# Two attention output projections, from fp32 operands to fp16 high and low parts

**Profile.** One profiled execution on the slowest core, in us unless ns is written; L12 is line 12 of the kernel. 1 busy time (PEld: TensorE's weight loads), 2 busy tenths in 40 slices (PEclk: granted clock), 3 DMA queues, 4 the chain that ended last, 5 costly groups with the idle time before them and its releaser, 6 DMA issues. The chain is left out here.

```text
span 446.4 us, 14661 instructions; the slowest of 8 cores (438.6 to 446.4 us)
## 1 busy us (share of the span) xinstructions
PE 402.1 (90%) x5856; PEld 292.8 (66%) x5856; DVE 356.1 (80%) x965; ACT 295.4 (66%) x597; POOL 141.5 (32%) x259
## 2 busy tenths in 40 slices
PE   6779999998999977789999999999999999998893
PEld 6457676676677865556767776777777777665362
DVE  3579999999974243687999999999999999998481
ACT  2668878789797657554676767676677767763022
POOL 3022322423211432013145325532543354234401
PEclk9699999999999999998999999999999999999699
DMA  7962131331222110000011011001100100000000
GB/s 158 306 205 28 13 73 15 66 69 15 33 54 26 38 40 14 22 25 26 2 37 37 2 38 37 14 25 37 37 14 26 37 13 2 13 14 13 1 13 24
DMA packets 42599, 18.58 MB, mean 42 GB/s; under 512 B 34082, under 2 KB 40482, under 8 KB 42404
## 3 DMA queue, kind: packets, MB, share of 16 engines
q1 hardware_dynamic: 42532, 17.64, 16.2%
HBM read 13.44 MB, written 4.19 MB: 40 GB/s over the span
## 5 line engine op out<-in xcount | busy, mean ns | idle before, releaser
L128 DVE TENSOR_REDUCE mx<-scores 128x8 bf16<-128x1024 f32 x64 | 75.9, 1210 | 1.4 <-PE scores L104 1.3
L104 PE MATMUL scores<-wgu,xqt 128*128 128x352 f16 x384 | 67.2, 313 | 0.0
L110 ACT ACTIVATE e<-scores 128x1024 f32<-128x1024 f32 x64 | 62.4, 1037 | 3.6 <-PE scores L104 2.7
L110 ACT ACTIVATE q<-work,qk_scale 128x256 f16<-128x256 f32 x96 | 41.9, 473 | 14.4 <-PE work L104 14.4
L104 PEld LDWEIGHTS scores<-wgu,xqt 128*128 128x128 f16 x384 | 35.8, 98 | 15.9
L134 POOL TENSOR_TENSOR var_f<-mv_f,eps 128x1 f32<-128x1 f32 x16 | 3.9, 246 | 122.8 <-DVE mv_f L113 122.8
L110 ACT ACTIVATE scores<-bias_kq 128x1024 f32<-128x1024 f32 x32 | 32.8, 1024 | 13.8 <-DVE mx L128 13.7
L110 ACT ACTIVATE hqt<-work 128x384 f16<-128x384 f32 x64 | 27.8, 487 | 14.9 <-PE work L104 14.9
L104 PE MATMUL work<-e,v 128*32 128x128 f32 x1024 | 36.5, 277 | 0.7 <-ACT e L110 0.7
L104 PE MATMUL work<-wdn,hqt 128*128 128x256 f16 x288 | 36.3, 273 | 0.0
L122 DVE SCALAR_TENSOR_TENSOR hh<-th,scores 128x352 f32<-128x352 f32 x32 | 16.7, 521 | 20.3 <-ACT th L110 20.3
(11 more groups left out here) (157 smaller groups left out, 1001.3 us busy)
## 6 DMA issues: line engine op xcount, KB each, us to landing
wraw<-w_ffn SPq DMA_DIRECT2D x3, 768.0 KB, 13.3
x_o<-x SPq DMA_DIRECT2D x16, 128.0 KB, 2.3
ctx_dram<-ctx SPq DMA_DIRECT2D x16, 128.0 KB, 3.3
wraw<-ctxt SPq DMA_DIRECT2D x4, 512.0 KB, 5.0
att<-ctx_dram SPq DMA_DIRECT2D x16, 128.0 KB, 2.1
out<-y_sb SPq DMA_DIRECT2D x16, 128.0 KB, 1.7
xt_a<-xt SPq DMA_DIRECT2D x3, 512.0 KB, 15.0
wcross<-w_cross SPq DMA_DIRECT2D x1, 1024.0 KB, 18.9
```

Of the source, the lines that this page charges most:

```text
L104: return self.carry(self.engine.matmul(*args, **kwargs))
L110: return self.carry(self.engine.activation(*args, **kwargs))
L128: return self.carry(self.engine.tensor_reduce(*args, **kwargs))
```

**Old kernel.**

- median time: 446.03 us (445.58 to 446.25, 3 runs)
- profiled execution: its own time: 447.92 us
- profiled execution: span of the slowest core: 446.4 us
- cores' spans: 438.6 to 446.4 us
- PE busy over the span: 402.1 us (90%)
- DVE busy: 356.1 us (80%)
- ACT busy: 295.4 us (66%)
- POOL busy: 141.5 us (32%)
- 316.10 to 331.20 us, one step of the second loop: PE, DVE, ACT busy of 15.10: 14.80, 14.15, 10.81 us

**Reference program.**

```python
def _L0_attn_ref(x, Wq, bq, Wk, bk, Wv, bv, Wo, bo, et_gate, is_gate, time_bias):
    ...
    attn = jax.nn.softmax(scores, axis=-1)
    context = jnp.matmul(attn, V)
    context = context.transpose(0, 2, 1, 3, 4).reshape(Bb, Tt, D)
    return context @ Wo.T + bo

def _L0_xattn_ref(xq, xkv, Wq, Wkv, Wout, bout):
    ...
    x = jnp.einsum('bhxy,byhd->bxhd', att, v).reshape(B, SQ, H)
    return x @ Wout.T + bout
...
x = _layernorm(x + _L0_attn_ref(x, ...))
x = _layernorm(x + _L0_xattn_ref(x, ctx_1024, ...))
x = _layernorm(x + _L0_ffn_ref(x, ...))
```

**Modification.** The weights of both output projections are scaled by 16 and split into two fp16 parts, as the other weights already are, in the first loop. Each projection becomes its bias product and six fp16 products in place of the fp32 ones. For the self-attention rows (`o`) ScalarE makes the high part, TensorE subtracts it in PSUM through the negated identity, and ScalarE copies the rest; the projection itself is issued later in TensorE's order, behind the transposition of the cross context and the last part of the query projection. For the cross-attention rows (`n`) ScalarE makes the high part and VectorE subtracts it. The residuals take off the scale.

```diff
-            t.cn = sb("cn_" + n, [P, KC, P])
+            t.cn = sb("cn_" + n, [P, 2, KC, P], F16)
...
             def by_token_biased(to, lhs, w, bias):
                 pe.matmul(to[:, 0:D], ones[:, :], bias, start=True, stop=False)
-                for c in range(KC):
-                    ins = pe.matmul(to[:, 0:D], lhs[:, c, :], w[:, c, :], start=False, stop=(c == KC - 1))
+                for n, (x_part, w_part) in enumerate(PARTS):
+                    for c in range(KC):
+                        ins = pe.matmul(to[:, 0:D], lhs[:, x_part, c, :], w[:, w_part, 3, c, :], start=False,
+                                        stop=(n == len(PARTS) - 1 and c == KC - 1))
...
                     project_query(0)
                     project_query(1)
                 if o is not None:
+                    pe.wait_ge(s["cn_high_o"], o + 1)
+                    take_off(bank[1], flat(no.cn[:, 0, :, :])).then_inc(s["cn_rest_o"], 1)
+                if ga is not None:
+                    pe.wait_ge(s["xt_high_c"], ga + 1)
+                    take_off(scores[:, 2, :], flat(xqt16[:, 0, :, :])).then_inc(s["xt_rest_c"], 1)
+                if cx is not None:
+                    pe.wait_ge(s["ct_b"], cx + 1)
+                    turn(bank[2], a.ct, 4).then_inc(s["tok_b"], 1)
+                if sc is not None:
+                    pe.wait_ge(s["xt_b"], sc + 1)
+                    project_query(2).then_inc(s["q_ps_b"], 1)
+                if o is not None:
                     if o == 0:
                         keys_values("turned")
                     pe.wait_ge(s["cn_o"], o + 1)
-                    by_token_biased(bank[1], no.cn, wself[:, 3, :, :], out_bias[:, 0, :]).then_inc(s["wo_o"], 1)
+                    by_token_biased(bank[1], no.cn, wself16, out_bias[:, 0, :]).then_inc(s["wo_o"], 1)
...
-                if ga is not None:
-                    pe.wait_ge(s["xt_high_c"], ga + 1)
-                    take_off(scores[:, 2, :], flat(xqt16[:, 0, :, :])).then_inc(s["xt_rest_c"], 1)
-                if cx is not None:
-                    pe.wait_ge(s["ct_b"], cx + 1)
-                    turn(bank[2], a.ct, 4).then_inc(s["tok_b"], 1)
-                if sc is not None:
-                    pe.wait_ge(s["xt_b"], sc + 1)
-                    project_query(2).then_inc(s["q_ps_b"], 1)
...
                 if cx is not None:
                     pe.wait_ge(s["cn_n"], cx + 1)
-                    by_token_biased(bank[2], nb.cn, wcross[:, 3, :, :], out_bias[:, 1, :]).then_inc(s["wo_n"], 1)
+                    by_token_biased(bank[2], nb.cn, wcross16, out_bias[:, 1, :]).then_inc(s["wo_n"], 1)
...
+                if o is not None:
+                    act.wait_ge(s["cn_rest_o"], o + 1)
+                    act.activation(flat(no.cn[:, 1, :, :]), bank[1][:, 0:D], ACT.Copy).then_inc(s["cn_o"], 1)
                 if ga is not None:
                     act.wait_ge(s["xt_rest_c"], ga + 1)
                     copy_part(1).then_inc(s["xt_c"], 1)
...
+            def low_normalised(t, n, src, tile):
+                dve.wait_ge(s["cn_high_" + n], tile + 1)
+                dve.tensor_tensor(flat(t.cn[:, 1, :, :]), src[:, 0:D], flat(t.cn[:, 0, :, :]), ALU.subtract)\
+                   .then_inc(s["cn_" + n], 1)
...
                     stats(no, "o", halves_o)
                     if o == 0:
                         low_keys_of_mem(range(9, 10))
+                if cx is not None:
+                    low_normalised(nb, "n", bank[2], cx)
                 if ga is not None:
                     dve.wait_ge(s["h0"], ga + 1)
                     round_h[0].maxima(hh[:, 0, :])
```

More of the change, by code:

```diff
@@ L69 @@
     "mt_ps_a mt_a score_a0 score_a1 exp_a0 exp_a1 pv_a ct_a tok_a ctxn_a ctx_out0 ctx_out1 "
-    "x_in0 x_in1 att_in0 att_in1 cn_ps_o cn_o wo_o stat_o rstd_o shift_o x1 xt_ps_b xt_high_b xt_rest_b xt_b sums_done "
+    "x_in0 x_in1 att_in0 att_in1 cn_ps_o cn_high_o cn_rest_o cn_o wo_o stat_o rstd_o shift_o x1 xt_ps_b xt_high_b xt_rest_b xt_b sums_done "
     "mem_in0 mem_in1 mem_in2 mem_in3 mem_high mem_split kv_ps kv_high k_low q_ps_b q_b q_rest_b q_low_b v_b max_ps_b0 max_ps_b1 max_b0 max_b1 mt_ps_b mt_b "
-    "score_b0 score_b1 exp_b0 exp_b1 pv_b ct_b tok_b ctxn_b cn_ps_n cn_n wo_n stat_n rstd_n "
+    "score_b0 score_b1 exp_b0 exp_b1 pv_b ct_b tok_b ctxn_b cn_ps_n cn_high_n cn_n wo_n stat_n rstd_n "
     "x2_norm xq_c xt_ps_c xt_high_c xt_rest_c xt_c gate0 up0 gate1 up1 tanh0 tanh1 h0 h1 rnd0 rnd1 hf0 hf1 "
@@ L158, in build @@
         wcross = sb("wcross", [P, 4, KC, D])
-        wself16 = sb("wself16", [P, 2, 3, KC, D], F16)
-        wcross16 = sb("wcross16", [P, 2, 3, KC, D], F16)
+        wself16 = sb("wself16", [P, 2, 4, KC, D], F16)
+        wcross16 = sb("wcross16", [P, 2, 4, KC, D], F16)
         wraw = sb("wraw", [P, PIECES, PIECE])
@@ L542, in _ @@
             pe.wait_ge(s["sums_done"], 1)
+            pe.wait_ge(s["w_split"], 3 + 4 + 1)
             keys_values("attention")
@@ L592, in _ @@
                     pe.wait_ge(s["att_in" + str(o % 2)], 16 * (o // 2 + 1))
-                    turn(bank[1], att[:, o % 2, :], KC).then_inc(s["cn_ps_o"], 1)
+                    turn_whole(bank[1], att[:, o % 2, :], KC).then_inc(s["cn_ps_o"], 1)
                 if sc is not None:
@@ L617, in _ @@
                 if o is not None:
-                    if o == 0:
-                        keys_values("turned")
-                    pe.wait_ge(s["cn_o"], o + 1)
-                    by_token_biased(bank[1], no.cn, wself[:, 3, :, :], out_bias[:, 0, :]).then_inc(s["wo_o"], 1)
-                    if o == 0:
-                        keys_values("first norm")
-                        keys_values("first x1")
+                    pe.wait_ge(s["cn_high_o"], o + 1)
+                    take_off(bank[1], flat(no.cn[:, 0, :, :])).then_inc(s["cn_rest_o"], 1)
                 if ga is not None:
@@ L633, in _ @@
                     project_query(2).then_inc(s["q_ps_b"], 1)
+                if o is not None:
+                    if o == 0:
+                        keys_values("turned")
+                    pe.wait_ge(s["cn_o"], o + 1)
+                    by_token_biased(bank[1], no.cn, wself16, out_bias[:, 0, :]).then_inc(s["wo_o"], 1)
+                    if o == 0:
+                        keys_values("first norm")
+                        keys_values("first x1")
                 if cx is None and dn is not None:
@@ L808, in _ @@
                     high_of_x(i + 2)
-                if 0 <= i - FIRST_CROSS < 3:
+                if 0 <= i - FIRST_CROSS < 4:
                     act.wait_ge(s["wcross_in"], 16)
                     high_weights(wcross16, wcross, i - FIRST_CROSS, 1)
+                if i - FIRST_CROSS == 4:
+                    high_weights(wself16, wself, 3, 1)
                 if 0 <= i - FIRST_CROSS - 3 < 2:
@@ L851, in copy_normalised @@
                     at_least(act, "wo_" + n, tile)
-                    act.activation(flat(t.cn[:, :, :]), src[:, 0:D], ACT.Copy).then_inc(s["cn_" + n], 1)
+                    act.activation(flat(t.cn[:, 0, :, :]), src[:, 0:D], ACT.Copy).then_inc(s["cn_high_" + n], 1)
                 if sc is not None:
@@ L861, in _ @@
                         copy_keys_values("turned")
-                        copy_keys_values("first norm")
                 if sc is not None:
@@ L873, in _ @@
                     act.activation(a.ct[:, :], bank[2], ACT.Copy).then_inc(s["ct_b"], 1)
+                if o is not None:
+                    act.wait_ge(s["cn_rest_o"], o + 1)
+                    act.activation(flat(no.cn[:, 1, :, :]), bank[1][:, 0:D], ACT.Copy).then_inc(s["cn_o"], 1)
+                    if o == 0:
+                        copy_keys_values("first norm")
                 if ga is not None:
@@ L1165, in _ @@
                     out_rows = small_sb[:, SMALL["bo"].start:SMALL["bout"].stop]
-                    dve.tensor_copy(flat(out_bias)[high, :], out_rows[high, :])
-                    link(dve.tensor_copy(out_high[low, :], out_rows[low, :]))
-                    dve.tensor_tensor(flat(out_bias)[low, :], out_rows[low, :], out_high[low, :], ALU.subtract)\
+                    dve.tensor_scalar(flat(out_bias)[high, :], out_rows[high, :], W_SCALE, None, ALU.mult)
+                    link(dve.tensor_scalar(out_high[low, :], out_rows[low, :], W_SCALE, None, ALU.mult))
+                    dve.scalar_tensor_tensor(flat(out_bias)[low, :], out_rows[low, :], W_SCALE, out_high[low, :],
+                                             ALU.mult, ALU.subtract)\
                        .then_inc(s["sums_done"], 1)
                 part = i - 1 - FIRST_CROSS
-                if 0 <= part < 3:
+                if 0 <= part < 4:
                     low_weights(wcross16, wcross, part, 1, 4 + part)
+                if part == 4:
+                    low_weights(wself16, wself, 3, 1, 4 + part)
                 if 0 <= p < PIECES:
@@ L1314, in _ @@
                     dve.wait_ge(s["wo_o"], o + 1)
```

(4 more changed lines are left out.)

**Outcome.** New time over old: 1.0299, so slower.

The changed kernel takes 459.9 us (median of 4 runs, 458.13 to 461.16) against 446.14 us before in the same comparison: a ratio of 1.0299, 95% interval 1.026 to 1.0338. It is slower by 13.8 us. In the profiled executions the spans of the slowest core are 459.6 and 446.4 us.

A forecast was written before the change was run, and what follows sets the result against it. TensorE was taken to set the second loop's pace, busy 14.80 of 15.10 us; steps growing from 15.13 to about 15.7 us over thirteen or fourteen steps add 8 us, giving 453.5 us, range 449 to 457.5.

The forecast's parts named there:

- The saving on TensorE: Second loop, TensorE: two fp16 projections save 0.42 us, the new subtraction costs 0.11, so 0.3 us a step is saved.
- The hole that the old order filled: Second loop: ScalarE's copies stay put; TensorE, without the projection in front, arrives almost a microsecond early and waits.
- The length of a step: Second loop: a step takes about 15.7 us instead of 15.13.
- Gate and up: Feed-forward's first products on TensorE, second loop: start near 313.5 instead of 312.84, 0.6 us later.
- the cross projection: Second loop: TensorE waits 0.3 us for VectorE's subtraction, about what the fp16 products save, so little gain.
- The first steps: Start of the second loop: no term of their own; only thirteen or fourteen steps holding all stages counted, 8 us more.
- The way to the other side: Second loop: ScalarE's chain moves up with TensorE's earlier subtractions, stalls close, 0.3 us a step saved, 442 us; faster 0.08.
- VectorE's added work: Second loop, VectorE: its added 0.4 us falls into an idle stretch before the second tanh.
- the extra weight splits: Splitting the output projection weights into fp16 parts in the first loop: extra time small, no figure given.

**Why the prediction was right in direction and mechanism and too small in size.**

Forecast were 453.5 us, 449 to 457.5; measured were 459.9. The main cause of the slowdown is the new place of the self-attention output projection in TensorE's order. Moving that fp32 projection alone, with no other edit, took the kernel to 457.33 us against 447.38, a ratio of 1.0225 (1.0184 to 1.0266), and a full step of the second loop from 15.13 to 16.04 us; the whole change measured 1.0299 (1.026 to 1.0338). The second cause is the split itself: with all of its work but the projection back in front, the kernel still took 454.56 us, 1.0168 (1.012 to 1.0216). From the start of the second loop to the end, on cores whose granted clock stayed at 1.00 but for the last 3 us, it was 288.6 us before, 299.4 with the order alone, 296.3 with the split and the projection in front, and 300.3 with the whole change (one core of one execution each). The two causes do not add up, as the late place hides the split's second trip through ScalarE in a full step.

**The saving on TensorE: right, and small.** Forecast was 0.42 us a step for two projections, less 0.11 for the new subtraction. In the trace after, the projection of the self-attention rows takes 0.76 us with its bias where it took 0.98, that of the cross-attention rows 0.87 where it took 1.07. The Trainium skill, page "FP8 and Floating Point Precision", section "TensorE Precision Notes", says that a true fp32 product makes four passes through the array. This trace agrees: a 256-column fp32 product moves the next start on by 0.435 us (0.87 for two), an fp16 one by 0.109, four times less. Three products in place of one therefore keep three quarters of the time.

**The hole that the old order filled: right.** Forecast was that ScalarE's chain of copies would stay where it is and TensorE would wait for it. The last of them, of the cross-attention context, ends 1.35 us after the first query products start, before and after. TensorE came earlier, stood 0.36 us for the feed-forward input's copy and 0.38 us for the context's, and ran the projection after them. With all of the change's work but the projection back in front, and its low part copied earlier, both waits were gone, one of 0.35 us for the low part came in, and a full step fell from 15.89 to 15.48 us.

**The length of a step: the first mis-sized term.** Forecast was about 15.7 us; it is 15.89. Gate and up, the feed-forward's first products, start 0.68 us later, not 0.6: the transposition of the cross context, which was to take 0.43 us, takes 0.49 after its wait. To that comes the cross projection, forecast as even: TensorE waits 0.26 us for VectorE's subtraction and saves 0.20, and with that part of the change alone a full step was 15.20 us and the kernel 449.23 against 447.38. With the self projection's part alone a full step was 15.82 us in nearly every step: +0.69 and +0.07 make up the +0.76. Most of the miss was rounding. The forecast's own terms give 0.64 us for gate and up (a start at 313.48 where it was 312.84), and 0.09 for the cross projection (a wait of 0.3 less 0.21 saved), 15.86 us a step; it took 0.6 and nothing. On a core at full clock thirteen steps grew (3 to 15, as forecast); 0.76 in place of 0.57 in each is 2.5 us.

**The first steps: the term that was left out.** The sum had full steps only. Step 0, the first of the second loop, grew from 7.62 to 10.03 us, because TensorE waits 1.18 us for the high part of the self rows ahead of key and value products, and 1.41 us for the low part behind ScalarE's copies of them; step 1 lost 0.78 us again: the query's last part now goes out ahead of the projection, which fills a wait of 0.93 us that TensorE had there for ScalarE's copy of the query. Net 1.6 us. With the order alone moved, step 0 stayed at 7.62 and step 1 fell to 9.11 as well; with the self projection split, its order included, step 0 was 10.32.

**The way to the other side: refuted.** A faster kernel was to come from ScalarE's copies moving up with TensorE's earlier work. They did not move up. ScalarE's wait for TensorE's subtraction on the query input is 0.66 us in both traces: the copies hang on that, not on the projection.

**VectorE's added work: right.** Its 0.39 us subtraction was to fall into the idle stretch before the second tanh. That stretch was 0.40 us long before and is not listed any more after; as TensorE's gate and up come later, VectorE waits 1.02 us for the first tanh, 0.38 before.

**The rest: the clock and the start of the slowest core.** The span of the slowest core grew by 13.2 us, but it is not the same core in the two traces (4 and 2). On core 6, at full clock from the second loop's start until its last 3 us in both, the span grew from 438.6 to 450.5, 11.9 us: 0.2 up to step 0, 1.6 in steps 0 and 1, 9.1 in steps 3 to 14, 0.9 from step 15 to the end. On the two slowest cores step 4 hides its growth, 18.51 to 18.66 us where core 6 has 16.93 to 17.68, as the granted clock fell in it. The windows view of step 4 before, on the slowest core and then on core 6 (columns as in the windows below; the granted clock is third from the end):

```profile
198.88:217.39 18.51, 16.54 (x196) 12.26 (x193) 15.34 (x49) 10.75 (x24) 5.05 (x9) 0.91 0.06 15
```

```profile
195.69:212.62 16.93, 14.96 (x197) 11.05 (x194) 15.34 (x49) 10.76 (x24) 5.07 (x9) 1.00 0.05 17
```

In the slowest core's step the clock was 0.50 (1.2 GHz) from 202.7 to 205.9 us, and 1.00 (2.4 GHz) around that. The same happened between step 15 and the end. In these two stretches the slowest core lost 4.6 us against core 6 before and 5.0 after, so the clock adds some 0.5 us, an estimate. The other 0.9 us lies ahead of step 0, whose start scattered over the cores from 149.39 to 154.00 us before and from 150.23 to 154.30 after, with a mean of 152.1 and 152.2: the extra weight splits, forecast as small, do not show there.

One reading is worth care. Over one full step TensorE's busy time went from 14.83 to 15.10 us, while by the spacing of starts its work shrank. The windows view of one step, before and then after (us, step length, busy us of PE, PEld, DVE, ACT, POOL with counts, granted clock, DMA share, GB/s):

```profile
316.10:331.23 15.13, 14.83 (x195) 10.93 (x194) 14.18 (x44) 10.81 (x23) 6.17 (x13) 1.00 0.10 29
```

```profile
303.00:318.89 15.89, 15.10 (x199) 10.81 (x197) 14.58 (x46) 10.91 (x24) 6.36 (x12) 1.00 0.09 26
```

The Trainium skill, page "Perfetto Trace Analysis", section "Tensor Engine Instruction (MATMUL, LD_WEIGHTS)", says that the end of a TensorE instruction is estimated from its size. The rows bear that out: a 256-column product is listed with 0.27 us though the next starts after 0.11, so each of the new waits of 0.36 and 0.38 us is listed as some 0.16 us of work and about 0.2 of idling. Starts, not busy time, gave the numbers above. The granted clock is 1.00 in both stretches, so it has no part in the difference of a step.

**What to carry to other kernels.**

Before moving an instruction to a later place in an engine's order, ask what it hides where it stands: work that runs during another engine's chain is free there, and moved behind that chain it costs nearly its whole length, as the wait that it filled comes into the open (0.91 us a step for a projection of 0.97 here). Splitting an operand to save passes adds a round trip through another engine; compare its latency with the saving (here 0.2 us a projection against waits of 0.26 and 0.35 us). A sum over full steps should also look at the first ones, where the same order meets other neighbours.

**What was not expected of the hardware.**

The turn of the cross context, four 128-column fp32 transposes, moves the next start on by 0.49 to 0.50 us when TensorE waits for its input, and by 0.43 to 0.44 us when it does not (the last in the kernel before and in the one with the order undone). A wait thus cost 0.06 us more than its own length. The fp16 bias product of 256 columns lost only some 0.01 us that way: its next start came 0.12 us later after a wait (309.27 to 309.39) and 0.11 without one (305.12 to 305.23). Why the two differ is not shown.
